# Queries and attention output stored block by block, two head groups side by side

## The edit

In q's buffer the 512 tokens of a tile are now divided into 16 blocks of 32, and in each block two groups of heads lie next to each other (order b, u, block, v, 32 queries; chunk c of before has b = c % 2, u = c // 4, v = c // 2 % 2). So 64 neighbouring columns hold the same 32 queries of two groups of heads. The scores take them as one stationary operand: per pair 16 products of 64x64 tiles in place of 32 of 64x32. The product with v writes 128 neighbouring columns, the copy of its result and all writers and readers of q follow the new order, and the raw operands of the output projection are read in 8 runs of 32 columns. The differences for that projection are made by two operations of 512 columns each in place of one of 1024.

```diff
-    Q3 = chunks(qbuf, TILE)
+    Q4 = qbuf.rearrange("p (b u k v q) -> p b u k v q", b=2, u=2, v=2, q=QB)
+    QS = chunks(qbuf, 2 * TILE)
...
+        if j < J_K:
+            return Q4[:, :, m, 8 * n:8 * n + 8, j - J_Q, :]
...
+            def moving(name, u, n):
+
+                if name == "o":
+                    return [Q4[:, c % 2, u, 8 * n:8 * n + 8, c // 2, :] for c in range(4)]
+                return [SRC[name][:, 4 * u + c, 256 * n:256 * n + 256] for c in range(4)]
...
-                        mm = T.matmul(bank[:, co, :], w[:, 256 * ch + 128 * co: 256 * ch + 128 * co + 128],
-                                      mov[:, ch, :], start=(s in (0, 1, 4) and ch == 0 and co == 0),
+                        out = by_block(bank[:, co, :]) if name == "o" and s in SEG_RAW else bank[:, co, :]
+                        mm = T.matmul(out, w[:, 256 * ch + 128 * co: 256 * ch + 128 * co + 128], mov[ch], start=(s in (0, 1, 4) and ch == 0 and co == 0),
...
                     for b in range(2):
-                        for g in range(4):
+                        for u in range(2):
                             for par in range(2):
                                 col = 512 * par + 128 * b + 64 * sub
-                                mm = T.matmul(psX[32 * g:32 * g + 32, col:col + KB],
-                                              Q3[64 * par:64 * par + 64, 2 * g + b, qo:qo + QB],
+                                mm = T.matmul(psX[64 * u:64 * u + 64, col:col + KB],
+                                              QS[64 * par:64 * par + 64, 2 * b + u, 2 * qo:2 * qo + 2 * QB],
                                               K3[64 * par:64 * par + 64, b, qo:qo + KB], start=True, stop=True,
-                                              tile_position=(64 * par, 32 * g))
+                                              tile_position=(64 * par, 64 * u))
...
-                            out = psZ[64 * par:64 * par + 64, 512 * sub:512 * sub + 256].rearrange(
-                                "p (g b q) -> p g b q", g=4, b=2)[:, :, b, :]
+                            out = psZ[64 * par:64 * par + 64, 512 * sub + 128 * b:512 * sub + 128 * b + 128]
...
+            def make_t_o(t, i):
+
+                V.wait_ge(t_seg, SLOTS * t + FIRST["o"] - (2, 5, 3, 1)[i])
+                V.wait_ge(s_o, NPAIR * t + NPAIR)
+                for b in range(2):
+                    o = lambda u, n: Q4[:, b, u, 8 * n:8 * n + 8, :, :]
+                    T = [tbuf[x].rearrange("p (v b k q) -> p b k v q", v=2, b=2, q=QB)[:, b] for x in range(4)]
+                    if i == 0:
+                        op = V.tensor_tensor(T[0], o(0, 1), o(0, 0), op=ALU.subtract)
...
-                        S.copy(dst, A3).then_inc(s_c11, 1)
+                        S.copy(dst, A3 if j == J_KV else by_block2(A3)).then_inc(s_c11, 1)
...
-                        S.copy(Q3[:, :, PAIR0[p]:PAIR0[p] + 96].rearrange("p c (s q) -> p c s q", q=QB)[:, :, 0:3:2, :],
-                               psZ.rearrange("p (s c q) -> p c s q", s=2, q=QB)[:, 0:8, :, :]).then_inc(s_o, 1)
+                        qo = 2 * PAIR0[p]
+                        S.copy(QS[:, :, qo:qo + 192].rearrange("p c (s q) -> p c s q", q=2 * QB)[:, :, 0:3:2, :],
+                               psZ.rearrange("p (s c q) -> p c s q", s=2, q=2 * QB)[:, 0:4, :, :]).then_inc(s_o, 1)
```

More of the change, by code:

```diff
@@ L173, in build_program @@
     yout3 = yout.rearrange("(c p) t -> p c t", p=128)
-    SRC = {"xn": XN, "xk": XK3, "xr": XR3, "ka": KA, "o": Q3}
+    SRC = {"xn": XN, "xk": XK3, "xr": XR3, "ka": KA}
     BCAST = [psX[:, 0:512], psX[:, 512:1024], psY[:, 0:512], psZ[:, 512:1024]]
@@ L185, in out_view, with q_chunk @@
             return (K3, VT3)[m][:, :, HALO + 256 * n: HALO + 256 * n + 256]
-        buf = Q3 if j < J_K else KA if j < J_R else R3
+        if j < J_K:
+            return Q4[:, :, m, 8 * n:8 * n + 8, j - J_Q, :]
+        buf = KA if j < J_R else R3
         c = 4 * m + 2 * ((j - 1) % 2)
         return buf[:, c:c + 2, 256 * n: 256 * n + 256]
+    def q_chunk(c):
+        return Q4[:, c % 2, c // 4, :, c // 2 % 2, :]
+    by_block = lambda v: v.rearrange("p (k q) -> p k q", q=QB)
+    by_block2 = lambda v: v.rearrange("p c (k q) -> p c k q", q=QB)
     opnd = lambda o: ring[:, 1024 * (o % NRING): 1024 * (o % NRING) + 1024]
@@ L344, in segment @@
                 name = source(j)
-                src = SRC[name]
                 ti = 5 * t + TIDX[name]
@@ L351, in segment @@
                 if s == 0:
-                    bank, mov = A3, src[:, 0:4, 0:256]
+                    bank, mov = A3, moving(name, 0, 0)
                     if name == "xn" and j == J_KV:
@@ L369, in segment @@
                 elif s == 1:
-                    bank, mov = C3, T3D[1]
+                    bank, mov = C3, [T3D[1][:, ch, :] for ch in range(4)]
                     T.wait_ge(v_t[1], ti + 1)
@@ L373, in segment @@
                 elif s == 2:
-                    bank, mov = A3, src[:, 4:8, 0:256]
+                    bank, mov = A3, moving(name, 1, 0)
                     T.wait_ge(s_s1, bi + 1)
@@ L378, in segment @@
                 elif s == 3:
-                    bank, mov = C3, T3D[2]
+                    bank, mov = C3, [T3D[2][:, ch, :] for ch in range(4)]
                     T.wait_ge(v_t[2], ti + 1)
@@ L382, in segment @@
                 elif s == 4:
-                    bank, mov = B3, T3D[0]
+                    bank, mov = B3, [T3D[0][:, ch, :] for ch in range(4)]
                     T.wait_ge(v_t[0], ti + 1)
@@ L386, in segment @@
                 elif s == 5:
-                    bank, mov = C3, T3D[3]
+                    bank, mov = C3, [T3D[3][:, ch, :] for ch in range(4)]
                     T.wait_ge(v_t[3], ti + 1)
@@ L390, in segment @@
                 else:
-                    bank, mov = B3, src[:, 4:8, 256:512]
+                    bank, mov = B3, moving(name, 1, 1)
                     T.wait_ge(v_c22, bi + 1)
@@ L608, in mix @@
                                        op0=ALU.mult, op1=ALU.add).then_inc(done, 1)
+            def make_t_o(t, i):
[6 more added lines that the diff above has]
+                        op = V.tensor_tensor(T[0], o(0, 1), o(0, 0), op=ALU.subtract)
+                    elif i == 1:
+                        op = V.tensor_tensor(T[1], o(1, 1), T[0], op=ALU.subtract)
+                    elif i == 2:
+                        op = V.tensor_tensor(T[2], o(1, 1), o(0, 1), op=ALU.subtract)
+                    else:
+                        op = V.tensor_tensor(T[3], o(1, 0), T[1], op=ALU.subtract)
+                op.then_inc(v_t[i], 1)
             def make_t(t, name, i):
+                if name == "o":
+                    make_t_o(t, i)
+                    return
                 src = SRC[name]
@@ L618, in make_t @@
                         V.wait_ge(s_ka, 8 * t + 8)
-                    elif name == "o":
-                        V.wait_ge(s_o, NPAIR * t + NPAIR)
                     op = V.tensor_tensor(T3D[0], src[:, 0:4, 256:512], src[:, 0:4, 0:256], op=ALU.subtract)
@@ L632, in evacuate @@
                 j, s = k // SEG, k % SEG
+                shaped = by_block2 if J_Q <= j < J_K else lambda v: v
                 bi = NB * t + j
@@ L657, in evacuate @@
                 elif s == 4:
-                    V.tensor_tensor(C22V if staged else out_view(j, 1, 1), C22V, B3, op=ALU.add).then_inc(v_c22, 1)
+                    V.tensor_tensor(C22V if staged else out_view(j, 1, 1), shaped(C22V), shaped(B3),
+                                    op=ALU.add).then_inc(v_c22, 1)
                 elif s == 5:
-                    V.tensor_tensor(S1V if staged else out_view(j, 1, 0), S1V, C3, op=ALU.add).then_inc(v_c21, 1)
-                else:
-                    V.tensor_tensor(U2V if staged else out_view(j, 0, 1), U2V, B3, op=ALU.add).then_inc(v_c12, 1)
+                    V.tensor_tensor(S1V if staged else out_view(j, 1, 0), shaped(S1V), shaped(C3),
+                                    op=ALU.add).then_inc(v_c21, 1)
+                else:
+                    V.tensor_tensor(U2V if staged else out_view(j, 0, 1), shaped(U2V), shaped(B3),
+                                    op=ALU.add).then_inc(v_c12, 1)
             def softmax_a(t, p):
@@ L829, in vector_program @@
                         for c in range(2):
-                            V.scalar_tensor_tensor(Q3[:, 4 + c, :], Q3[:, 4 + c, :], qnw[:, 0:1],
-                                                   BCAST[2 + c], op0=ALU.mult,
+                            V.scalar_tensor_tensor(q_chunk(4 + c), q_chunk(4 + c), qnw[:, 0:1],
+                                                   by_block(BCAST[2 + c]), op0=ALU.mult,
                                                    op1=ALU.mult).then_inc(v_app, 1)
@@ L836, in vector_program @@
                             qc = (0, 1, 6, 7)[c]
-                            V.scalar_tensor_tensor(Q3[:, qc, :], Q3[:, qc, :], qnw[:, 0:1], BCAST[c], op0=ALU.mult,
```

(15 more changed lines are left out.)

## The program it belongs to

```python
xn = layernorm(x)                                  # 4 x 4096 x 1024, float32
# attention: 16 query heads, 4 key/value heads of 64, window of 17 keys
q = rmsnorm(xn @ wq.T); k = rmsnorm(xn @ wk.T); v = xn @ wv.T
bias = slope[h] * (key - query), -inf outside query-16 <= key <= query
o = softmax(q @ k.T / 8 + bias) @ v
attn = o @ wo.T
# feed-forward with a shift by one token
xr = mu_r*xn + (1-mu_r)*prev(xn);  xk = mu_k*xn + (1-mu_k)*prev(xn)
ffn = sigmoid(xr @ W_r.T) * (square(relu(xk @ W_k.T)) @ W_v.T)
return x + attn + ffn
```

## Where the time went without the edit

| What | Value |
|---|---|
| Time, median of 3 executions | 1222.54 us (1222.52 to 1224.32) |
| The profiled execution's own time | 1223.46 us |
| Its span on the slowest core | 1221.9 us (the cores: 1217.6 to 1221.9) |
| PE (matmul) busy | 1200.0 us, 98% |
| DVE (VectorE) busy | 610.0 us, 50% |
| ACT (ScalarE) busy | 258.1 us, 21% |
| Granted TensorE clock | 0.996 to 0.999 of full speed on the 8 cores |
| Chain that ended last | PE 95%, DVE 2%, DVE's sequencer 1% |
| of it the scores' line (412) | 2% |
| of it the line of the product with v (435) | 2% |

### Its profile

One profiled execution on the slowest core, in us unless ns is written; L12 is line 12 of the kernel. 1 busy time (PEld: TensorE's weight loads), 2 busy tenths in 40 slices (PEclk: granted clock), 3 DMA queues, 4 the chain that ended last, 5 costly groups with the idle time before them and its releaser, 6 DMA issues.

```text
span 1221.9 us, 20758 instructions; the slowest of 8 cores (1217.6 to 1221.9 us)
## 1 busy us (share of the span) xinstructions
PE 1200.0 (98%) x7958; PEld 1012.7 (83%) x7958; DVE 610.0 (50%) x747; ACT 258.1 (21%) x359; POOL 135.4 (11%) x84
## 2 busy tenths in 40 slices
PE   5999999999999999999999999999999999999998
PEld 5788788888888878888888878888888887888887
DVE  5856666758841345554652154563655125535131
ACT  2011234410001124431001113542000112244000
POOL 0000000034300000004420000002422000000341
PEclk9999999999999999999999999999999999999999
DMA  6554454454884444364677444436466453446551
GB/s 182 190 172 160 163 168 149 138 209 164 244 247 140 142 132 123 128 199 140 172 194 221 139 135 136 125 122 204 150 184 187 138 154 122 124 137 182 152 149 52
DMA packets 67055, 194.60 MB, mean 159 GB/s; under 512 B 8080, under 2 KB 18960, under 8 KB 66960
## 3 DMA queue, kind: packets, MB, share of 16 engines
q1 hardware_dynamic: 65776, 193.22, 50.8%
q10 hardware_dynamic: 1184, 0.07, 0.1%
HBM read 161.80 MB, written 31.46 MB: 158 GB/s over the span
## 4 chain that ended last, share of the span: by engine, by line
PE 95%; DVE 2%; DVEq 1%; DMA 1%; issue 1%; ACT 0%; POOLq 0%; ACTq 0%; SPq 0%
PE psC L396 37%; PE psB L396 25%; PE psA L396 24%; PE psX L412 2%; PE psZ L435 2%; PE psY L422 1%; DVEq L776 1%; PE psX L445 1%; PE psZ L441 1%; DMA xbuf<-xin 1%; PE psY L463 0%; PE psZ L501 0%; PE psX L501 0%; PE psZ L455 0%; PE psY L465 0%
## 5 line engine op out<-in xcount | busy, mean ns | idle before, releaser
L396 PE MATMUL psC<-t,ring 128*128 128x256 f32 x2112 | 482.3, 381 | 0.8 <-DVE u2buf L644 0.5
L396 PEld LDWEIGHTS psC<-t,ring 128*128 128x128 f32 x2112 | 398.8, 190 | 64.1 <-issue 10.8
L396 PE MATMUL psB<-t,ring 128*128 128x256 f32 x704 | 160.4, 381 | 0.0
L396 PEld LDWEIGHTS psB<-t,ring 128*128 128x128 f32 x704 | 132.1, 190 | 24.2 <-issue 7.1
L396 PE MATMUL psA<-xnbuf,ring 128*128 128x256 f32 x640 | 147.1, 383 | 0.9 <-ACT s1buf L883 0.9
L396 PEld LDWEIGHTS psA<-xnbuf,ring 128*128 128x128 f32 x640 | 121.8, 191 | 19.3 <-issue 2.0
L883 ACT COPY s1buf<-psA 128x512 f32<-128x512 f32 x44 | 25.8, 586 | 437.3 <-PE psA L396 390.0
L656 DVE TENSOR_TENSOR c22buf<-s1buf,psC 128x512 f32<-128x512 f32 x44 | 30.3, 688 | 158.1 <-PE psC L396 157.8
L1027 POOL TENSOR_TENSOR rbuf<-rbuf,xrbuf 128x512 f32<-128x512 f32 x8 | 10.1, 1267 | 885.8 <-DVE rbuf L649 885.8
L644 DVE TENSOR_TENSOR u2buf<-s1buf,psC 128x512 f32<-128x512 f32 x44 | 30.3, 688 | 121.7 <-PE psC L396 120.1
L396 PE MATMUL psB<-xnbuf,ring 128*128 128x256 f32 x320 | 72.4, 378 | 0.0
(11 more groups left out here) (179 smaller groups left out, 1218.5 us busy)
## 6 DMA issues: line engine op xcount, KB each, us to landing
ring<-w_raw SPq DMA_DIRECT2D x132, 512.0 KB, 4.0
ring<-w_sum SPq DMA_DIRECT2D x132, 512.0 KB, 3.9
w_sum<-ring SPq DMA_DIRECT2D x44, 512.0 KB, 4.1
xrbuf<-xin SPq DMA_DIRECT2D x16, 512.0 KB, 9.7
yout<-rbuf SPq DMA_DIRECT2D x32, 256.0 KB, 5.2
xbuf<-xin SPq DMA_DIRECT2D x6, 1024.0 KB, 9.5
aux<-w_raw SPq DMA_DIRECT2D x11, 512.0 KB, 6.1
xbuf<-xin SPq DMA_DIRECT2D x8, 256.0 KB, 9.2
```

What stands on the lines that cost most here:

```text
L396: mm = T.matmul(bank[:, co, :], w[:, 256 * ch + 128 * co: 256 * ch + 128 * co + 128], mov[:, ch, :], start=(s in (0, 1, 4) and ch == 0 and ...
```

## Measured

Change in run time: -0.25%.

The changed kernel takes 0.9975 of the time of the kernel before (95% interval 0.9964 to 0.9987), that is 3.1 us less (1.6 to 4.4): about 1220.3 us against 1223.35 (medians of the executions compared). The plain medians of the 17 executions of each, 1246.35 and 1224.32 us, contain executions in which some cores were granted a lower clock, and these are left out of the comparison.

A forecast was written before the change was run, and what follows sets the result against it. The prediction took TensorE to bound the attention stretch. The scores' 9.3 us saving, less a little for what follows and some tenths for VectorE's extra operations, left 8.5 us: likeliest 1214 us, range 1209 to 1223.5.

The forecast's parts named there:

- That TensorE bounds the attention stretch and a shortening there shortens the kernel: Attention stretch of tile 1: TensorE busy 99.96 of 100 us, so shortening its work there shortens the time.
- The term of the scores: Attention scores: a pair falls from 0.74 to about 0.45 us, saving 0.29 us over 32 pairs, 9.3 us.
- That VectorE's added operations cost "some tenths": End of tile 0, VectorE busy 30.68 of 36 us: its extra operations cost some tenths of a us there.
- That reading q in runs of 32 costs TensorE nothing: Output projection's raw operands, 384 records or 84 us, read in runs of 32: no loss expected.
- The forecast's rival: Scores stay at 0.74 us a pair, output projection's broken reads cost 4 us: 1226.5 us; chance of slower 0.12.

## Review

### Why the prediction was right in kind and wrong in size

The forecast was 1214 us, 8.5 us faster; measured were 3.1 us. The main cause of the measured outcome: a pair's scores fell from 0.74 to 0.61 us only, since each of the array's four places took 58 ns from one record with 64 weight columns to the next, whether 48 or 24 columns moved past (42 ns with 32 weight columns, in tiles of 64x32). That gave 4.8 us over the 32 pairs, and new waits of TensorE on VectorE at the end of the first of the four token tiles took 2.4 us back.

- **That TensorE bounds the attention stretch and a shortening there shortens the kernel: right.** With the scores alone put back to 64x32 tiles, the four attention stretches grew by 5.0 us in sum, and the kernel from 0.9975 to 1.0021 of the time before.

- **The term of the scores, a saving of 0.29 us a pair or 9.3 us in all: mis-sized, and this is the step that failed first.** It scaled the 0.60 us of the product with v by moving columns, to 0.45 us a pair. Two things were wrong in it. The moving columns don't set the scores' time: with 24 keys in place of 48 a pair took 0.60 us against 0.61. What counts is the stationary side: with 32 query columns in place of 64, at the same count of records, it took 0.48 us (in that run the array was also divided in 64x32 again, so the weight columns and the division aren't parted). And 0.14 us of a pair is fixed: with the products made twice a pair took 1.08 us, 0.47 for the second set. So the records fell by half, but each went from about 9.4 to 14.7 ns, 0.60 to 0.47 us in all. The term measured 4.8 us, 0.15 a pair on the average (over the 0.13 of an ordinary pair, since eight of the 32 had taken 0.77 to 0.99 us before and all take 0.61 now). The product with v, with 64 weight columns and 128 moving ones, is paced otherwise: its rounds of four records follow every 109 ns, and it was no model for products of 48 moving columns.

- **That VectorE's added operations cost "some tenths": wrong, it was 2.4 us.** The forecast saw how little room there is, but worked no price out. Each pair of half-size differences took 3.43 us in place of 2.29 where GpSimd was at work, three in a row, and TensorE then stood idle for 0.51 and 1.79 us (0.20 before). With one operation a difference the time was 0.9960 of the kernel before, and TensorE's time from the end of the first tile's attention to the next fell from 190.35 to 188.11 us. With two operations on neighbouring columns it stayed at 3.43 and 190.34, so the runs of 32 were not the cause. Where GpSimd was idle, one difference took 1.21 us and a pair 1.29. So beside GpSimd's work an instruction waited up to 1.07 us, one of 1024 columns (2.29 less 1.22) as one of 512 (1.75 less 0.68), and two half-size ones waited twice. The wait isn't always that long: weight sums of 1024 columns, made between the differences, had waited 0.23, 0.23 and 0.69 us in the kernel before, and no longer waited in the changed one. GpSimd's own instructions are stretched as well: one took 1.27 us by itself and 1.51 to 2.25 in this stretch. The Trainium skill, page "SBUF — State Buffer", section "SBUF: two separate sides", says that VectorE and GpSimd share a pair of ports as an exclusive lock, that a VectorE instruction with two SBUF inputs and a GpSimd one that reads SBUF compete for it, and that the first to start has it for its whole instruction. The traces agree: the wait goes by the instruction, not by the columns, and an evacuation with one operand in PSUM took 0.69 us beside a running GpSimd instruction as without one. In the later tiles the pairs also took 2.36 us in place of 1.22 to 1.58, but there no weight sums are made and VectorE has room: TensorE's stretches between the attentions of the later tiles stayed at 187.05 us.

- **That reading q in runs of 32 costs TensorE nothing: right.** The records stayed at 379 ns, the segments at 3.45 us, and the stretches between the later tiles' attention at 187.05 us.

- **The forecast's rival, no gain in the scores and a loss from reading q in short runs (1226.5 us):** neither happened, but its reason, twice as many weight columns a load with four places to hide them, points at what ate most of the scores' gain. The forecast named it and gave it no share in the likeliest sum. The Trainium skill, page "TensorEngine Tiling (Array Packing)", section "Instruction Overhead", says that a product with one moving column takes as long as one with about 60. The 24 against 48 keys agree with that (0.60 and 0.61 us); the 0.48 us with fewer weight columns shows that it isn't the whole price.

That a place is occupied, and not the array as a whole at a common pace, is seen in the starts of the changed kernel's records: four within 20 ns, one in each place, then a pause of 38 ns. What stays open is what fills the 58 ns: the load of 64 weight columns, or something that comes with the division in 64x64, since the run with 32 weight columns changed both. How the eight places of the kernel before came to 9.4 ns a record was not isolated either.

### What to carry to other kernels

Fewer, larger products in a tiled array save less than their count says when the weight columns stay the same: 64 records of 32 columns and 32 of 64 carry the same 2048 columns a pair, and only 0.13 of 0.74 us went. Before scaling from another group of products, ask which of its sides, weights, moving columns or count, sets its time, and take off the fixed part of a group (0.14 of 0.61 us here). And a VectorE operation with two SBUF operands should not be split where GpSimd works: look at what the trace shows for the same operation with GpSimd busy and idle, and count up to that difference once for each instruction, and against the room of the tightest stretch, not the average.

### What the runs showed of the hardware that was not expected

- The moving columns of a small product can be free: 24 or 48 of them, 0.60 or 0.61 us for 32 records in 64x64 tiles.
- A group of 64x64 products between products of the whole array has a fixed part of about 0.14 us beside its records; the weight loads stand still for 0.33 us ahead of each such group. That the change of the array's division causes it was not isolated.
- In 64x64 tiles with new weights for each product, four records start 7 ns apart, one in each place, and the next four 58 ns after them; with 128 moving columns (the product with v) 109 ns.
- A VectorE operation of 512 columns with two SBUF operands took 0.68 us beside an idle GpSimd and up to 1.75 us beside a busy one; one of 1024 columns 1.21 and up to 2.29, in other places 1.40, 1.45, 1.58 or 1.91.
- TensorE reads a float32 moving operand in runs of 32 columns as fast as a straight one: 379 ns a record, 3.45 us a segment.
